# Rope products, their sum and the squares on VectorE instead of GpSimd, for all half batches but the first

## The chip, the cores and the metric

The kernel runs on one core of a Trainium2 chip. The metric is the device time of one execution in microseconds; lower is better. Times below are medians of executions. Profiles are single executions, recorded by the hardware profiler.

## The reference

Input `x` is 2 batches of 1024 tokens of 128 features. What is computed, cut to its core:

```
xn = layernorm(x)
s  = xn + global_latent_attn(rmsnorm(xn, norm1_w))     # 16 query heads, 4 key/value heads of 8
s  = s  + local_gqa_attn(rmsnorm(s, norm2_w))          # window of 32 tokens
g  = silu(moe(xn))                                     # 8 experts of 256, the best 4 of 8 weighted
out = x + s * g

# in both attentions:
q, k = rope(q), rope(k)                                # pairs (e, o): e*cos - o*sin, e*sin + o*cos
q, k = qk_norm(q), qk_norm(k)                          # x * rsqrt(mean(x*x) + eps), per head
probs = softmax(mask(q k^T / sqrt(8)));  o = probs v
```

The rotation keeps the length of each pair, so the kernel takes the squares for `qk_norm` from `q` and `k` before the rotation.

## The kernel before

Each of the five engines runs a program of its own, in order. A list made by `schedule()` (L76) gives the steps of all of them in one common order; each engine walks through the list and issues what it has to do for a step. Semaphores order the engines among each other. So an engine's queue is the order of the list, and a wait at its head holds all that stands behind it.

The tokens are worked in **half batches** of 512 (4 tiles of 128): `qh` 0 to 3 are those of the global attention (2 batches x 2 halves), 4 to 7 those of the local one. For each, the steps "Q" make queries, keys and values: statistics, norm, transposes on TensorE, projection, then

- `project0`, `project1`: VectorE scales the projection out of PSUM into `qk` (L1039) and `v` (L1041);
- `swap` and `squares`: VectorE multiplies the swapped pairs by the sines, the even elements in the one step and the odd ones in the other (L1053, 320 elements a partition each), and sums the squares per head (L1058);
- on GpSimd, at `project1`: the squares `sq = qk * qk` (L912; for `qh` 0 ScalarE does them, L784) and the product with the cosines `rot = qk * cos` (L916); at `squares`: the sum `rot = rot + rtmp` (L920). Each has 128 x 640 elements;
- `newton1`, `newton2`: VectorE makes the reciprocal root by small steps (L1062, L954 to L963);
- `rotate`, `split`, `copies`: VectorE scales `rot` (L1068), splits it into two fp16 parts (L1074, L1075) and copies them (L1079, L1080) into `stk`;
- `turn`: SyncE starts 4 transposing DMAs from `stk` to `qkT` (L411); for the local halves it then moves keys and values into blocks (`kz`, `vb`).

The stages. Until 27 us: loads, weights, and the whole of `qh` 0, whose transposed parts TensorE waits for before its first scores. From 27 to 211 us the global attention: 72 units "G" of scores (L584, with mask L582), exponentials on ScalarE (L802) and values (L597), with `qh` 1 to 5 and the router laid between the units by hand. Each finished query tile goes through a chain of short steps in one PSUM bank `M`: VectorE copies it (L1153), TensorE turns it (L606), VectorE normalises (L1129, L1130), TensorE turns back (L611), VectorE copies (L1136), TensorE projects (L615), VectorE adds the residual (L1141). The next tile's L606 waits for that L1141. The router ends with transposes (L564) and copies to `wT` (L1124) through one bank. From 211 us the FFN: for each of 64 pieces TensorE makes gate and up (L708) and down (L736), ScalarE the silu (L830), VectorE three instructions (L1183, L1192, L1195). `qh` 6 and 7 and the local attention are laid between the pieces.

GpSimd has other work in the same list: eight products "V" for the low parts of the gate and up weights (L931, waiting only for ScalarE's high parts), four clearings of the value blocks `vb` (L888, L890) and the band mask (L896 to L902, built in a part of `xsq`), all placed between units 12 and 33. VectorE uses `xsq` for the squares of the local statistics (L1017).

The helper `link` puts a semaphore on an instruction and makes its own engine wait for it, so that the next instruction sees the result.

Of the kernel before, what the change touches and what calls it, by code (L numbers as in the profile page):

```python
# [20 lines left out]
H, KVH, HD = 16, 4, 8  # L21
# [6 lines left out]
HEADS = H + KVH  # L28
# [32 lines left out]
HT = T // 2  # L61
# [103 lines left out]
def gated_attention_moe_kernel(nc, hidden, n1, n2, g_wq, g_kvd, g_ku, g_vu, g_wo, l_wq, l_wk, l_wv, l_wo,  # L165
                               r_w, r_b, gu_w, gu_b, dn_w, dn_b, c32, c16, out):
    fp32, fp16, i32 = mybir.dt.float32, mybir.dt.float16, mybir.dt.int32
    ALU = mybir.AluOpType
# [5 lines left out]
    with ctx:  # L174
# [679 lines left out]
        def _(pool):  # L854
# [49 lines left out]

            def qkv(qh, k):
                h, ph = qh % 2, STAGES[qh // 2][1]
                if k == "project1":
                    pool.wait_ge(s_pev, 2 * qh + 2)
                    if qh > 0:
                        pool.wait_ge(s_stk, qh)  # L910
                    if qh > 0:
                        nc.gpsimd.tensor_tensor(sq[:, :, :], qk[:, :, :], qk[:, :, :], ALU.mult).then_inc(s_sq, 1)  # L912
                    heads = lambda a: a[:, :, :].rearrange("p (t h) d -> p t h d", t=HT)
                    cos = rope[ph][:, h * HT * HD:(h + 1) * HT * HD].rearrange("p (t o d) -> p t o d", t=HT, o=1) \
                        .to_broadcast([128, HT, HEADS, HD])
                    nc.gpsimd.tensor_tensor(heads(rot), heads(qk), cos, ALU.mult).then_inc(s_cos, 1)  # L916
                if k == "squares":
                    pool.wait_ge(s_cos, qh + 1)
                    pool.wait_ge(s_sin, 2 * qh + 2)
                    nc.gpsimd.tensor_tensor(rot[:, :, :], rot[:, :, :], rtmp[:, :, :], ALU.add).then_inc(s_rot, 1)  # L920

            def global_step(u):
# [18 lines left out]
        def _(dve):  # L941
# [45 lines left out]
            def qkv(qh, k):  # L987
# [24 lines left out]
                if k == "stats" and ph == "l":  # L1012

                    s4 = xsq[:, :, :]
                    xx = x[:, b, h * HT:(h + 1) * HT, :]
                    dve.wait_ge(s_x1, b * T + (h + 1) * HT)
                    link(nc.vector.tensor_tensor(s4, xx, xx, ALU.mult))  # L1017
                    link(nc.vector.tensor_reduce(rs[:, qh % 2, 2, :], s4, AXX, ALU.add))
                    link(nc.vector.tensor_scalar(rs[:, qh % 2, 3, :], rs[:, qh % 2, 2, :], ROOT / D, ROOT * RMS_EPS, ALU.mult, ALU.add))
# [22 lines left out]
                                            r.rearrange("p (t o q) -> p t o q", o=1, q=1).to_broadcast([128, 2, KVH, HD]), ALU.mult) \  # L1042
                        .then_inc(s_pev, 1)
                if k in ("swap", "squares"):

                    w = 0 if k == "swap" else 1
                    if qh > 0 and w == 0:
                        dve.wait_ge(s_rot, qh)
                    dve.wait_ge(s_pev, 2 * qh + 2)
                    sin = rope[ph][:, (T + h * HT) * HD:(T + (h + 1) * HT) * HD].rearrange("p (t o d w) -> p t o d w", t=HT, o=1, w=2)  # L1050
                    q5 = qk[:, :, :].rearrange("p (t h) (d w) -> p t h d w", t=HT, w=2)
                    r5 = rtmp[:, :, :].rearrange("p (t h) (d w) -> p t h d w", t=HT, w=2)
                    nc.vector.tensor_tensor(r5[:, :, :, :, w], q5[:, :, :, :, 1 - w],  # L1053
                                            sin[:, :, :, :, w].to_broadcast([128, HT, HEADS, HD // 2]), ALU.mult).then_inc(s_sin, 1)
                if k == "squares":

                    dve.wait_ge(s_sq, qh + 1)
                    link(nc.vector.tensor_reduce(msq[:, :], sq[:, :, :], AXX, ALU.add))  # L1058
                if k == "newton1":

                    c = ROOT / (QKSCALE * QKSCALE)
                    link(nc.vector.tensor_scalar(msq[:, :], msq[:, :], c / HD, c * RMS_EPS, ALU.mult, ALU.add))  # L1062
                    rsqrt(rn[:, :], msq[:, :], HH, (0,))
# [205 lines left out]
```

## Time and profile before

| | us |
|---|---|
| median of 3 executions | 417.54 (416.35 to 418.79) |
| the profiled execution | 418.83 |
| its span, first to last instruction | 417.1 |
| TensorE busy in the span | 377.8 |
| VectorE busy | 307.8 |
| ScalarE busy | 247.5 |
| GpSimd busy | 63.1 |

A view of the timeline gives for each instruction its start, its length, engine, line, operation, tiles and shapes; "x8" is a run of eight merged into one row; in brackets stands the idle time of the engine just before it and what ended that. A length counts from the moment the engine takes up the instruction, so one that is kept from its operands shows a longer length than another of its shape. The views by form give the mean of all instructions of a line and shape. "PEclk" is the TensorE clock that was granted, as a share of 2.4 GHz. GpSimd's spans are rough.

### The profile page before, as it was taken

Reading aid. Unit: us, or ns where it says so; the run is one execution under the profiler, and the core shown is the slowest. Engines: PE = TensorE matmul, PEld = TensorE weight load, DVE = VectorE, ACT = ScalarE, POOL = GpSimd, SP = SyncE. Lnnn points to the kernel's source line nnn. Section 1 sums busy time; section 2 is a strip of 40 time slices with the busy share of each in tenths; the row PEclk is TensorE's granted clock in tenths of the full one; section 3 lists DMA queues with packets and bytes.
Section 4 is the critical chain, followed back from the end, with each engine's and each line's share of the span. In section 5 each row is a group of like instructions: output and inputs, shape, how many; then the busy total and the mean of one; then the engine's idle time right before and its main releaser. Section 6 shows DMA issues by size and latency. Waiting matters only on the chain.

```text
span 417.1 us, 6056 instructions
## 1 busy us (share of the span) xinstructions
PE 377.8 (91%) x2145; PEld 165.5 (40%) x2145; DVE 307.8 (74%) x695; ACT 247.5 (59%) x304; POOL 63.1 (15%) x94
## 2 busy tenths in 40 slices
PE   1987999879799999999999989999899999999993
PEld 0742324214222322322255445554444555545551
DVE  5878856983845596483379999789977797859773
ACT  1677887777657788789942626353453636373631
POOL 6306104761400120130003100021000000000000
PEclk9999999999959999999999999999999999999998
DMA  5920230040063002103200313302032240300000
GB/s 164 294 65 0 47 18 2 2 64 0 2 181 86 2 0 64 15 3 65 22 6 0 88 33 58 102 1 95 23 64 42 69 152 0 100 3 25 2 0 25
DMA packets 54127, 20.70 MB, mean 50 GB/s; under 512 B 40081, under 2 KB 49985, under 8 KB 54097
## 3 DMA queue, kind: packets, MB, share of 16 engines
q1 hardware_dynamic: 54096, 20.31, 20.8%
q8 instruction: 17, 0.28, 0.3%
q14 instruction: 14, 0.11, 0.1%
HBM read 13.16 MB, written 1.11 MB: 34 GB/s over the span
## 4 chain that ended last, share of the span: by engine, by line
PE 61%; DVE 23%; ACT 8%; issue 6%; DMA 1%; DVEq 0%; ACTq 0%
PE ps L708 13%; PE ps L597 12%; PE ps L736 8%; PE ps L584 7%; PE ps L582 4%; PE ps L542 3%; ACT P L802 3%; DVE P L1192 3%; DVE P L1183 2%; PE ps L668 2%; ACT L830 2%; PE ps L606 2%; DVE rtmp L1053 2%; PE ps L526 1%; DVE P L1195 1%
## 5 line engine op out<-in xcount | busy, mean ns | idle before, releaser
L802 ACT ACTIVATE P<-ps 128x1024 f32<-128x1024 f32 x144 | 139.5, 1023 | 40.1 <-PE ps L584 38.9
L830 ACT ACTIVATE P<-ps,gub 128x512 f32<-128x512 f32 x64 | 43.2, 686 | 64.2 <-PE ps L708 63.0
L597 PE MATMUL ps<-P,v 128*32 128x512 f32 x576 | 79.9, 629 | 0.0
L736 PE MATMUL ps<-P,dnT 128*128 128x512 f32 x128 | 65.7, 596 | 0.1
L1183 DVE TENSOR_SCALAR P<-ps,gub 128x512 f32<-128x512 f32 x64 | 47.7, 745 | 10.4 <-PE ps L708 10.4
L584 PE MATMUL ps<-qkT 32*128 32x512 f16 x288 | 50.3, 395 | 4.1 <-ACT P L802 2.8
L708 PE MATMUL ps<-xh,guh 128*128 128x512 f16 x128 | 48.7, 380 | 4.6 <-ACT P L830 4.4
L1192 DVE SCALAR_TENSOR_TENSOR P<-P,wb 128x512 f32<-128x512 f32 x64 | 46.1, 720 | 5.7 <-ACT P L830 5.4
L708 PE MATMUL ps<-xl,guh 128*128 128x512 f16 x128 | 48.5, 379 | 0.0
L708 PE MATMUL ps<-xh,gul 128*128 128x512 f16 x128 | 48.5, 379 | 0.0
L1195 DVE SCALAR_TENSOR_TENSOR P<-P 128x512 f32<-128x512 f32 x64 | 45.2, 707 | 2.2
L584 PEld LDWEIGHTS ps<-qkT 32*128 32x128 f16 x288 | 12.2, 91 | 67.0 <-ACT P L802 42.9
L912 POOL TENSOR_TENSOR sq<-qk 128x640 f32<-128x640 f32 x7 | 9.5, 1360 | 188.1 <-DVE v L1041 188.1
L736 PEld LDWEIGHTS ps<-P,dnT 128*128 128x128 f32 x128 | 23.8, 190 | 12.7 <-DVE P L1195 2.5
L1039 DVE TENSOR_TENSOR qk<-ps,rs 128x320 f32<-128x320 f32 x16 | 7.9, 491 | 18.4 <-PE ps L542 18.3
L708 PEld LDWEIGHTS ps<-xh,guh 128*128 128x128 f16 x128 | 12.6, 98 | 21.7 <-issue 9.2
L582 PE MATMUL ps<-yT,far 128*128 128x512 f16 x64 | 19.2, 382 | 1.7 <-ACT P L802 1.4
L813 ACT ACTIVATE P<-ps 128x512 f32<-128x512 f32 x32 | 17.4, 594 | 3.5 <-PE ps L651 3.4
L820 ACT ACTIVATE oT<-ps 128x512 f32<-128x512 f32 x8 | 4.8, 597 | 24.3 <-PE ps L673 24.3
L708 PEld LDWEIGHTS ps<-xh,gul 128*128 128x128 f16 x128 | 12.5, 98 | 15.1
L1153 DVE COPY oT<-ps 128x512 f32<-128x512 f32 x16 | 11.0, 687 | 9.9 <-PE ps L597 9.8
L708 PEld LDWEIGHTS ps<-xl,guh 128*128 128x128 f16 x128 | 12.5, 98 | 14.5 <-issue 10.3
(157 smaller groups left out, 498.4 us busy)
## 6 DMA issues: line engine op xcount, KB each, us to landing
wb<-combine_rows SPq DMA_DIRECT2D x8, 1024.0 KB, 5.8
P<-_L_ffn_gate_up_proj_dram SPq DMA_DIRECT2D x4, 512.0 KB, 6.7
xs<-in_L_attn_hidden_dram SPq DMA_DIRECT2D x4, 256.0 KB, 3.9
P<-in_L_ffn_down_proj_dram SPq DMA_DIRECT2D x1, 1024.0 KB
qkT<-stk SPq DMA_TRANSPOSE x32, 2.5
kz<-qkT SPq DMA_DIRECT2D x16, 32.0 KB, 2.0
vb<-v SPq DMA_DIRECT2D x32, 8.0 KB, 1.9
out_dram<-pair_gt SPq DMA_DIRECT2D x2, 256.0 KB, 2.3
```

The costliest lines, as they stand in the source:

```text
L542: last = nc.tensor.matmul((PR0, PR1)[i][:, j * PROJ:(j + 1) * PROJ], xT[:, (2 * i + j) * 128:(2 * i + j + 1) * 128], wproj[ph][:, :], star ...
L582: nc.tensor.matmul(PAIR[part][:, c * 512:(c + 1) * 512], far[:, :], queries, start=True, stop=False)
L584: last = nc.tensor.matmul(PAIR[part][:, (c % 2) * 512:(c % 2 + 1) * 512], kT[32 * c:32 * c + 32, b, kt * 128:(kt + 1) * 128], qT[32 * c:32 ...
L597: last = nc.tensor.matmul(OB[p % 2][32 * c:32 * c + 32, :], v[:, b, kt, c, :], P[:, u % 4, c * 512:(c + 1) * 512], start=first, stop=u in ...
L708: last = nc.tensor.matmul(RING[m % 3], w[:, 4 * e + quarter, :], src[:, b, x0:x0 + CH], start=(w, src) == (guh, xh), stop=w is gul)
L736: nc.tensor.matmul(Y, dnT[:, r, :], up[:, m % 4, :], start=False, stop=r == E * IT - 1).then_inc(s_dn, 1)
L802: nc.scalar.activation(P[:, u % 4, part * 1024:(part + 1) * 1024], PAIR[part], ACT.Exp, scale=EXP_SCALE).then_inc(s_ex, 1)
L813: nc.scalar.activation(local_p(lt)[:, 2 * half:2 * half + 2, :, :].rearrange("p a j q -> p (a j q)"), LS[n % 2], ACT.Exp, scale=EXP_SCALE) ...
L830: nc.scalar.activation(act_in[:, n % 4, :], RING[(2 * n) % 3], ACT.Silu, scale=ALPHA / ACC, bias=gub[:, e, i:i + 1]).then_inc(s_gs, 1)
L1183: nc.vector.tensor_scalar(up[:, n % 4, :], RING[(2 * n + 1) % 3], gub[:, e, IT + i:IT + i + 1], ACC * (1.0 + LIMIT), ALU.add, ALU.min).the ...
L1192: nc.vector.scalar_tensor_tensor(a, a, SILU_MAX, wb[:, r // IT, :], ALU.min, ALU.mult).then_inc(s_gw_, 1)
L1195: nc.vector.scalar_tensor_tensor(up[:, m % 4, :], up[:, m % 4, :], ACC * (1.0 - LIMIT), a, ALU.max, ALU.mult).then_inc(s_a, 1)
```

## The change

For `qh` 1 to 7 the squares, the product with the cosines and the sum move from GpSimd to VectorE. GpSimd does nothing any more for these half batches, and so passes over their steps without the waits for `s_pev`, `s_stk`, `s_cos` and `s_sin`. `qh` 0 stays as it is. VectorE does the cosine product in the step `swap` behind the sine product, the squares in the step `squares`, and the sum at the head of `newton1`. VectorE's wait for `s_rot` before it overwrites `rtmp` falls away. Since GpSimd's order no longer ties the band mask to the half batches, VectorE waits for `s_band` before it writes `xsq` in the statistics of the local halves.

```
 on GpSimd:
             def qkv(qh, k):
                 h, ph = qh % 2, STAGES[qh // 2][1]
+                if qh > 0:
+                    return
                 if k == "project1":
-                    pool.wait_ge(s_pev, 2 * qh + 2)
-                    if qh > 0:
-                        pool.wait_ge(s_stk, qh)
-                    if qh > 0:
-                        nc.gpsimd.tensor_tensor(sq[:, :, :], qk[:, :, :], qk[:, :, :], ALU.mult).then_inc(s_sq, 1)
+                    pool.wait_ge(s_pev, 2)
...
                     nc.gpsimd.tensor_tensor(heads(rot), heads(qk), cos, ALU.mult).then_inc(s_cos, 1)
                 if k == "squares":
-                    pool.wait_ge(s_cos, qh + 1)
-                    pool.wait_ge(s_sin, 2 * qh + 2)
+                    pool.wait_ge(s_cos, 1)
+                    pool.wait_ge(s_sin, 2)
                     nc.gpsimd.tensor_tensor(rot[:, :, :], rot[:, :, :], rtmp[:, :, :], ALU.add).then_inc(s_rot, 1)
 on VectorE:
                     dve.wait_ge(s_x1, b * T + (h + 1) * HT)
+                    dve.wait_ge(s_band, 4)
                     link(nc.vector.tensor_tensor(s4, xx, xx, ALU.mult))
...
                 if k in ("swap", "squares"):
-
                     w = 0 if k == "swap" else 1
-                    if qh > 0 and w == 0:
-                        dve.wait_ge(s_rot, qh)
                     dve.wait_ge(s_pev, 2 * qh + 2)
...
+                if k == "swap" and qh > 0:
+                    heads = lambda a: a[:, :, :].rearrange("p (t h) d -> p t h d", t=HT)
+                    cos = rope[ph][:, h * HT * HD:(h + 1) * HT * HD].rearrange("p (t o d) -> p t o d", t=HT, o=1) \
+                        .to_broadcast([128, HT, HEADS, HD])
+                    nc.vector.tensor_tensor(heads(rot), heads(qk), cos, ALU.mult).then_inc(s_cos, 1)
+                if k == "squares" and qh > 0:
+                    nc.vector.tensor_tensor(sq[:, :, :], qk[:, :, :], qk[:, :, :], ALU.mult).then_inc(s_sq, 1)
                 if k == "squares":
 
                     dve.wait_ge(s_sq, qh + 1)
                     link(nc.vector.tensor_reduce(msq[:, :], sq[:, :, :], AXX, ALU.add))
+                if k == "newton1" and qh > 0:
+                    dve.wait_ge(s_cos, qh + 1)
+                    dve.wait_ge(s_sin, 2 * qh + 2)
+                    nc.vector.tensor_tensor(rot[:, :, :], rot[:, :, :], rtmp[:, :, :], ALU.add).then_inc(s_rot, 1)
                 if k == "newton1":
```

## Rows read from the trace of the kernel before

**Rows 1.** The page: busy time per engine; the granted clock in 40 slices.

```profile
PE 377.8 (91%) x2145; PEld 165.5 (40%) x2145; DVE 307.8 (74%) x695; ACT 247.5 (59%) x304; POOL 63.1 (15%) x94
...
PEclk9999999999959999999999999999999999999998
```

**Rows 2.** Windows: stretch, length, each engine's busy us, granted clock, DMA.

```profile
92.00:96.00 4.00, 4.00 (x21) 1.17 (x17) 1.62 (x6) 2.96 (x3) 0.00 (x0) 0.57 0.12 28
113.00:123.00 10.00, 9.44 (x41) 1.89 (x41) 4.51 (x11) 4.84 (x5) 0.00 (x0) 0.50 0.49 135
219.00:245.00 26.00, 25.11 (x121) 13.17 (x120) 24.81 (x47) 11.17 (x16) 5.13 (x3) 1.00 0.14 41
270.00:300.00 30.00, 27.14 (x140) 14.91 (x139) 26.56 (x54) 12.49 (x18) 4.29 (x3) 1.00 0.10 36
```

**Rows 3.** TensorE's timeline: first scores, and four waits on VectorE.

```profile
27.09 0.60 PE L582 MATMUL ps<-yT,far 128*128 128x512 f16 x2 [0.23 <-DMA qkT<-stk]
...
78.39 0.66 PE L606 MATMUL ps<-k,oT 128*128 128x128 f32 x4 [1.29 <-DVE x L1141]
...
91.24 0.66 PE L606 MATMUL ps<-k,oT 128*128 128x128 f32 x4 [2.00 <-DVE x L1141]
...
113.56 1.01 PE L564 MATMUL ps<-k,cw 128*8 128x128 f32 x4 [2.63 <-DVE wT L1124]
...
297.42 0.71 PE L695 MATMUL ps<-wo_l,onT 128*128 128x128 f32 x4 [1.63 <-DVE onT L1169]
```

**Rows 4.** VectorE's groups by form: busy us, mean ns of one, idle before.

```profile
L1053 DVE TENSOR_TENSOR rtmp<-qk,k 128x320 f32<-128x320 f32 x16 | 16.7, 1057 | 0.3
...
L1068 DVE TENSOR_TENSOR rot<-rot,rn 128x640 f32<-128x640 f32 x8 | 6.5, 814 | 0.1
...
L1017 DVE TENSOR_TENSOR xsq<-x 128x512 f32<-128x512 f32 x4 | 2.7, 683 | 0.0
...
L957 DVE SCALAR_TENSOR_TENSOR rn<-ntmp,rn 128x80 f32<-128x80 f32 x8 | 1.9, 242 | 0.3
```

**Rows 5.** VectorE's timeline: held instructions, some with their neighbours left out.

```profile
68.57 1.62 DVE L1111 TENSOR_TENSOR pair_gt<-pair_gt,pair_eq 128x512 f32<-128x512 f32 x1
...
76.54 0.41 DVE L1062 TENSOR_SCALAR msq<-msq 128x80 f32<-128x80 f32 x1
...
79.07 1.08 DVE L963 SCALAR_TENSOR_TENSOR rn<-ntmp,rn 128x80 f32<-128x80 f32 x1
...
83.76 1.39 DVE L1079 COPY stk<-stk 128x512 f16<-128x512 f16 x1
...
87.19 1.12 DVE L1003 TENSOR_TENSOR rs<-rs,mv 128x4 f32<-128x4 f32 x1
...
108.99 0.98 DVE L1062 TENSOR_SCALAR msq<-msq 128x80 f32<-128x80 f32 x1
...
111.12 1.12 DVE L955 SCALAR_TENSOR_TENSOR ntmp<-rn 128x80 f32<-128x80 f32 x1
...
221.79 1.62 DVE L1195 SCALAR_TENSOR_TENSOR P<-P 128x512 f32<-128x512 f32 x1
...
282.90 1.34 DVE L1192 SCALAR_TENSOR_TENSOR P<-P,wb 128x512 f32<-128x512 f32 x1 [0.17 <-ACT P L830]
```

**Rows 6.** VectorE's timeline: the Newton chains of half batches 0 and 1.

```profile
18.39 1.00 DVE L1062 TENSOR_SCALAR msq<-msq 128x80 f32<-128x80 f32 x1
...
39.03 0.84 DVE L1062 TENSOR_SCALAR msq<-msq 128x80 f32<-128x80 f32 x1
...
41.80 1.25 DVE L963 SCALAR_TENSOR_TENSOR rn<-ntmp,rn 128x80 f32<-128x80 f32 x1
```

**Rows 7.** GpSimd's timeline: a clearing's begin, a low-weight product, two in a row.

```profile
39.30 0.52 POOL L888 MEMSET vb<- 128x512 f32 x1
...
41.80 1.16 POOL L931 TENSOR_TENSOR gul<-wb,guh 128x512 f16<-128x512 f32 x1
...
109.87 2.27 POOL L931 TENSOR_TENSOR gul<-wb,guh 128x512 f16<-128x512 f32 x2
```

## What I expect, and why

> **What bounds the kernel now.** I read the page's busy shares first: TensorE is at work for 91% of the span, VectorE for 74%, GpSimd for 15% [rows 1]. So the time is TensorE's work, plus the places where TensorE waits, plus the places where its clock is low. The chain of waits and TensorE's own timeline give these places. In the attention stage (27 to 211 us) three waits on VectorE stand out: before the head transposes at 78.39 (1.29 us) and 91.24 (2.00), both for a residual sum (L1141), and before the router transposes at 113.56 (2.63), for the first copy of `wT` (L1124) [rows 3]. Behind the second and the third the granted clock fell to its lower level (1.2 of 2.4 GHz): the mean is 0.57 over 92 to 96 us and 0.50 over 113 to 123 [rows 2]. This is where the 9s of the clock row break at its twelfth slice [rows 1]. TensorE works through those stretches at half rate, so they lost 4.0 x 0.43 = 1.7 us and 9.44 x 0.5 = 4.7 us.
>
> Why is VectorE late there? By form, the 16 rope products of L1053 take 1.06 us in the mean, though they have 320 elements and L1017 does 512 in 0.68 [rows 4]. The timeline shows the reason: when a two-input GpSimd product runs, VectorE's next instruction with SBUF operands only doesn't end until GpSimd's has. At 68.57 L1111 takes 1.62 us instead of 0.68, at 79.07 a small Newton step takes 1.08 instead of 0.24, at 87.19 a product of four elements takes 1.12 [rows 4, 5]. The change takes three such GpSimd products per half batch away, and what is left on GpSimd comes earlier.
>
> **What is added to VectorE.** Three instructions of 640 elements for each of seven half batches. The nearest row is L1068, the same shape with a broadcast operand: 0.81 us [rows 4]. L1017 scaled up, 0.68 x 640/512, gives 0.85; VectorE starts its next unlinked instruction a little before the last one ends, so 2.2 is a lower bound for the three and 2.6 an upper one. I take 3 x 0.81 = 2.43, 17 us in all. What counts is where they land.
>
> **Attention stage, half batches 2 and 3.** Ahead of the L1141 that ends the first wait, four instructions are held up now, from 68.57 (L1111) to 76.54 (L1062, 0.41) [rows 5]; over their free lengths they lose 0.94 + 1.24 + 0.87 + 0.22 = 3.27 us. All three new instructions come ahead of it too: 3.27 - 2.43 = 0.8 us earlier, of which 0.7 reaches TensorE. From there to the next L1141 three more are held, from 79.07 to 87.19, 0.84 + 1.10 + 0.96 = 2.9 us [rows 5], and nothing is added: the wait of 2.00 at 91.24 goes, and with it, I think, the 1.7 us of low clock. Before 113.56 VectorE waits for TensorE at 107, so only what lies behind counts: three held instructions, 108.99 to 111.12, lose 0.79 + 0.88 + 0.88 = 2.55 [rows 5]; squares and sum add 1.62; 0.9 us earlier. That leaves a wait of 1.7 of 2.63. A wait of 2.00 was followed by the low clock, one of 1.63 at 297.42 was not [rows 3]: it lies between, and nearer to the one without. I take the 4.7 us as gained, and keep the other case as a rival. What is late next there is TensorE itself, or ScalarE's exponentials. Sum: -0.7 - 2.0 - 0.9 = -3.6 of waits, -6.4 of clock.
>
> Half batches 1, 4 and 5: VectorE has idle time around them and TensorE does not wait for it in 4 and 5 (one wait of 0.4 aside); I cost them at nothing. That cover ends for half batch 1 if its parts are stacked over 2 us later than TensorE's own shift, when TensorE would stand before tile 4: bound 0 to +1.
>
> **The start, where GpSimd's other work goes.** GpSimd runs its steps in the order of the schedule, and the Q steps, whose waits held its queue, vanish for all later half batches. So right behind the first half batch's sum it runs on: four clearings of `vb` (2.5 us each, 39.30 to 41.80), the eight low-weight products (1.16 each) [rows 7], the band mask, one after the other, from 19.4 us to about 42 (19.4 + 4 x 2.5 + 8 x 1.16 = 38.7, and some 2.5 for the mask). Their inputs, ScalarE's high weights, are written in that order ahead of them. All this falls on VectorE's first chain (Newton, scale, split, stack), and the stacked parts are what TensorE waits for through a DMA at 27.09 [rows 3]. The order "sum, clear, low weights" was already run once, behind half batch 1, 20 us later: there L1062 (39.03) took 0.84, and the Newton step at 41.80 waited out the low-weight product, 1.25 instead of 0.24 [rows 6]. In the first chain L1062 already took 1.00 at 18.39, until the sum was over [rows 6]; the memset behind the sum kept it about 0.5 longer in the other case. The next low-weight product follows at once. Such a pair ran at 109.87 (2.27 for both) [rows 7], and the instruction between and the one after were both held (111.12: +0.88 [rows 5]). So +0.48 + 1.01 + 0.88 = **2.4 us** in the first chain. Upper bound: the third product just catches the copies, as L1079 at 83.76 (1.39 instead of 0.29) [rows 5]: 3.5. Lower bound: only one is met, 1.0. I take 2.4, since each term has its own row.
>
> What each would be by the Trainium skill ("SBUF — State Buffer", SBUF: two separate sides): VectorE instructions with two SBUF inputs are shut out only by a GpSimd instruction that reads SBUF, one-input ones in a fast mode by any. By that the clearing memsets leave most of the first chain alone, and the sum stays at 2.4; if memsets held them too, it would be about 2 us more. The trace agrees: beside the clearing the small steps keep 0.24.
>
> TensorE then stands 0.23 + 2.4 = 2.6 us before its first scores. Waits of 2.00 and 2.63 were each followed by the low clock [rows 2, 3], so I add one dip like the shorter one, **+1.7**; bounds 0 and 4.7.
>
> **FFN stage, half batches 6 and 7.** VectorE is at 24.81 of 26 us and at 26.56 of 30 here [rows 2]: nothing hides. Five of its instructions are held now, from 221.79 (L1195, 1.62) to 282.90 (L1192, 1.34), together 0.93 + 0.19 + 0.78 + 0.65 + 0.66 = 3.2 [rows 5]. Added: 2 x 2.43 = 4.9. Net **+1.7**, on the path since TensorE waits there for VectorE (1.63 at 297.42 [rows 3]). Bounds +0.5 and +4.9.
>
> The one new wait, of VectorE for the band mask before the statistics of half batch 4, costs nothing: the mask is done at about 38 us, that step comes after 120. The waits on VectorE's own results within a half batch cost one instruction's end each, inside the 0.81. The DMAs of each half batch (transposes, `kz`, `vb`) come behind its copies as before and move with them.
>
> **Sum** against the profiled execution (418.83 us, span 417.1): +2.4 + 1.7 - 3.6 - 6.4 + 1.7 = -4.2, so 414.6. That execution lies 1.3 above the median of the three; I set the forecast at **414.0**, between 414.6 and 413.3.
>
> **Rivals.** (a) The clock stays up at the start, as behind the 1.63 us wait: 1.7 less, 412.3. For it: TensorE is busy right up to that wait. Against: both longer waits of the trace. (b) The wait at 113.56, shortened to 1.7, still drops the clock: +4.7, 418.7. (c) Slower: the crowded start. The third low-weight product meets the copies (+1.1), and the clock stays down there as long as from 113 to 123, since the first units leave TensorE short gaps anyhow (+3.0 over my one dip), and (b) holds as well: 414.0 + 1.1 + 3.0 + 4.7 = 422.8. It decides from the point where the first scores begin later than 30 us at half clock. For it: every term has been seen once in this trace; against: all must come together. (d) GpSimd's work at the start does not hold the first chain (it meets gaps, or waits itself): -4.1, 409.9. (e) VectorE becomes the bound of the FFN stage with nothing given back: +4.9 instead of +1.7, 417.2. The Trainium skill ("Perfetto Trace Analysis", Optimizing Scalar/DVE Operations) speaks this way against the change: with a full VectorE, handing work to GpSimd may make sense. It says there too that the two share a port, so it may not help; the held rows bear out the second half more. That the change does not move what it says is no rival: the queues' orders follow from the code.
>
> **How the numbers follow.** Forecast 0.42, (a) 0.15, (b) 0.20, (c) 0.12, (d) 0.06, (e) 0.05. About 0.5% (2.1 us) is what a measurement can tell from no change: faster means below 415.4. That is the forecast, (a) and (d), 0.63, of which I move 0.03 to "same" for the forecast's upper edge. Same: (b), (e) and that, 0.28. Slower: (c), 0.12. The range leaves out (c) and half of (d): 410.0 to 419.5. The forecast's own range, with the bounds of the start and of the FFN stage, is 411.5 to 417.
>
> **What would show it.** L1053 at 0.48 each from half batch 1 on; GpSimd empty after 42 us; first scores at 29.5 instead of 27.09, with a low clock shortly after; no wait above 1 us near 91; a wait near 1.7 and a full clock near 113; VectorE 0.5 to 2 us later through both FFN half batches. The forecast is wrong if the clock falls where I keep it or the first chain is not held.

## The result, and the profile after

The changed kernel took 422.81 us in the median (420.52 to 423.43, 4 runs) beside 418.17 for the kernel before in the same group of runs (416.35 to 419.07): ratio 1.0125, 95% interval 1.0076 to 1.0173. I had forecast 414.0. In a later group of runs the same kernel took 420.59 (415.73 to 424.82, 12 runs) beside 417.72: ratio 1.0023, 0.9982 to 1.0064. The medians are 1.1% and 0.7% over those of before: slower in both groups, though the second interval includes no change. By how much differs from execution to execution, which is part of what follows. The ratios leave out executions over 1.5% above a kernel's fastest, three of these twelve among them; below I compare medians of all executions, which change by less than 0.9 us without them. The kernel before had 417.5 to 418.2 in the median beside every group of runs. The profiled execution took 422.88, its span 421.2, 4.1 us more than before.

The page of the kernel after: busy time per engine, and the granted clock in 40 slices of 10.5 us.

```profile
PE 381.7 (91%) x2145; PEld 166.6 (40%) x2145; DVE 306.0 (73%) x716; ACT 247.8 (59%) x304; POOL 30.2 (7%) x73
...
PEclk9995799999969999999999999999999999999999
```

GpSimd's work has halved and VectorE's total has not grown, although 21 instructions came to it: what it had lost while it was held, it got back [rows 1, 4]. By form (columns as in [rows 4]) the sine products went from 1.06 to 0.61 us, and the added instructions take 0.82:

```profile
L1048 DVE TENSOR_TENSOR rtmp<-qk,k 128x320 f32<-128x320 f32 x16 | 9.7, 614 | 0.1
...
L1054 DVE TENSOR_TENSOR rot<-qk,k 128x640 f32<-128x640 f32 x7 | 5.7, 816 | 0.0
```

The clock row has two breaks: the one near 120 us is still there (a 6), and a new one, a 5 and a 7, stands at 32 to 53 us.

TensorE's timeline after, the lines that answer to [rows 3]:

```profile
29.76 0.62 PE L582 MATMUL ps<-yT,far 128*128 128x512 f16 x2 [2.89 <-DMA qkT<-stk]
...
86.74 0.66 PE L606 MATMUL ps<-k,oT 128*128 128x128 f32 x4 [0.57 <-DVE x L1147]
...
97.52 0.65 PE L606 MATMUL ps<-k,oT 128*128 128x128 f32 x4
...
117.56 0.60 PE L564 MATMUL ps<-k,cw 128*8 128x128 f32 x4 [1.69 <-DVE wT L1130]
...
301.49 0.71 PE L695 MATMUL ps<-wo_l,onT 128*128 128x128 f32 x4 [2.23 <-DVE onT L1175]
```

Each line is the same work as in [rows 3]; the difference of the two starts is how far TensorE is behind. At the first scores it is 2.67 us behind, at the first residual wait 8.35, at the second 6.28, at `wT` 4.00, at the last 4.07. The waits shrank as forecast (1.29 to 0.57, 2.00 to none, 2.63 to 1.69), and yet TensorE loses another 6 us between 30 and 50. Its windows show where (columns as in [rows 2]):

```profile
30.00:47.00 17.00, 15.08 (x54) 4.83 (x56) 10.31 (x22) 7.69 (x8) 10.30 (x27) 0.51 0.14 29
92.00:96.00 4.00, 3.55 (x28) 0.99 (x26) 3.57 (x20) 4.00 (x5) 0.00 (x0) 1.00 0.41 92
118.00:126.00 8.00, 8.00 (x39) 1.61 (x38) 3.54 (x8) 4.97 (x5) 0.00 (x0) 0.57 0.50 144
221.50:247.50 26.00, 25.41 (x123) 13.55 (x123) 24.81 (x49) 11.34 (x16) 0.00 (x0) 1.00 0.13 41
```

TensorE is busy for 15 of the 17 us behind its first scores, with 54 matmuls, at a mean granted clock of 0.51, so nearly all at 1.2 GHz. The dip at 92 is gone, also further on, up to 118; behind the wait of 1.69 the clock still fell, for 6.8 us (10.2 before). In the FFN stage VectorE is as full as before.

(Where a length of low clock is given, here and below, it is summed from windows of half a microsecond.) VectorE's first chain, after, and then GpSimd beside it:

```profile
18.39 1.44 DVE L1068 TENSOR_SCALAR msq<-msq 128x80 f32<-128x80 f32 x1
...
21.76 0.24 DVE L960 SCALAR_TENSOR_TENSOR rn<-ntmp,rn 128x80 f32<-128x80 f32 x1
22.04 1.66 DVE L1074 TENSOR_TENSOR rot<-rot,rn 128x640 f32<-128x640 f32 x1
23.73 1.80 DVE L1080 CAST stk<-rot 128x640 f16<-128x640 f32 x1
```

```profile
17.78 1.54 POOL L917 TENSOR_TENSOR rot<-rot,rtmp 128x640 f32<-128x640 f32 x1 [0.50 <-DVE rtmp L1048]
19.25 0.52 POOL L888 MEMSET vb<- 128x512 f32 x1
...
21.76 2.96 POOL L928 TENSOR_TENSOR gul<-wb,guh 128x512 f16<-128x512 f32 x2
```

Right behind half batch 0's sum GpSimd goes on with a clearing and two low-weight products. L1068 is 0.44 longer than before (1.00 in [rows 6]), until the first memset is over. L1074 takes 1.66, against the 0.82 of the added instructions of its size, and L1080 1.80 (0.49 in a kernel in which no product runs beside it, e11 below): 0.84 and 1.31. Together with the 0.44 that is 2.6, nearly the whole delay of 2.67. Not all of the 1.31 is the second product's: that one ends at 24.7, and L1080 only at 25.53, some 0.3 later than its own 0.49 from there would give, beside the next clearing.

### The profile page after: what moved, and what is told of

It is laid out like the page before. It is cut to its first block, busy times and chain, and to the rows that moved or that the text cites. A ratio compares the mean times of both kernels' runs of the same rounds, so it can differ in the third digit from the quotient of the medians.

```text
span 421.2 us, 6047 instructions
## 1 busy us (share of the span) xinstructions
PE 381.7 (91%) x2145; PEld 166.6 (40%) x2145; DVE 306.0 (73%) x716; ACT 247.8 (59%) x304; POOL 30.2 (7%) x73
## 4 chain that ended last, share of the span: by engine, by line
PE 67%; DVE 16%; ACT 8%; issue 6%; DMA 1%; DVEq 0%; ACTq 0%
PE ps L708 14%; PE ps L597 13%; PE ps L736 9%; PE ps L584 9%; PE ps L582 4%; PE ps L542 4%; ACT P L802 4%; PE ps L668 3%; DVE P L1189 2%; DVE P L1198 2%; ACT L830 2%; PE ps L606 2%; PE ps L526 1%; ACT P L813 1%; ACT P L830 1%
## 5 line engine op out<-in xcount | busy, mean ns | idle before, releaser
L830 ACT ACTIVATE P<-ps,gub 128x512 f32<-128x512 f32 x64 | 43.2, 687 | 65.5 <-PE ps L708 64.3
L584 PE MATMUL ps<-qkT 32*128 32x512 f16 x288 | 51.6, 404 | 4.2 <-ACT P L802 2.9
L1198 DVE SCALAR_TENSOR_TENSOR P<-P,wb 128x512 f32<-128x512 f32 x64 | 43.7, 683 | 5.6 <-ACT P L830 5.2
L1201 DVE SCALAR_TENSOR_TENSOR P<-P 128x512 f32<-128x512 f32 x64 | 44.3, 692 | 2.2
L582 PE MATMUL ps<-yT,far 128*128 128x512 f16 x64 | 21.4, 420 | 4.4 <-DMA qkT<-stk 2.9
L1159 DVE COPY oT<-ps 128x512 f32<-128x512 f32 x16 | 11.0, 688 | 10.7 <-PE ps L597 10.5
L1135 DVE RECIPROCAL rec<-ps 128x16 f32<-128x16 f32 x16 | 4.1, 255 | 20.2 <-PE ps L606 20.2
L708 PEld LDWEIGHTS ps<-xh,gul 128*128 128x128 f16 x128 | 12.5, 98 | 15.1
```

The costliest lines, as they stand in the source:

```text
L582: nc.tensor.matmul(PAIR[part][:, c * 512:(c + 1) * 512], far[:, :], queries, start=True, stop=False)
L584: last = nc.tensor.matmul(PAIR[part][:, (c % 2) * 512:(c % 2 + 1) * 512], kT[32 * c:32 * c + 32, b, kt * 128:(kt + 1) * 128], qT[32 * c:32 ...
L708: last = nc.tensor.matmul(RING[m % 3], w[:, 4 * e + quarter, :], src[:, b, x0:x0 + CH], start=(w, src) == (guh, xh), stop=w is gul)
L830: nc.scalar.activation(act_in[:, n % 4, :], RING[(2 * n) % 3], ACT.Silu, scale=ALPHA / ACC, bias=gub[:, e, i:i + 1]).then_inc(s_gs, 1)
L1198: nc.vector.scalar_tensor_tensor(a, a, SILU_MAX, wb[:, r // IT, :], ALU.min, ALU.mult).then_inc(s_gw_, 1)
L1201: nc.vector.scalar_tensor_tensor(up[:, m % 4, :], up[:, m % 4, :], ACC * (1.0 - LIMIT), a, ALU.max, ALU.mult).then_inc(s_a, 1)
```

## The experiments

**Is it the crowded start?** e1_waits_kept: GpSimd does none of the moved arithmetic, but keeps the waits, so that its other work starts as late as before.

```diff
                 if qh > 0:
+                    if k == "project1":
+                        pool.wait_ge(s_pev, 2 * qh + 2)
+                        pool.wait_ge(s_stk, qh)
+                    if k == "squares":
+                        pool.wait_ge(s_sin, 2 * qh + 2)
                     return
```

> The changed kernel, but GpSimd keeps its waits for half batches 1 to 7 (on the projection, the stacked parts, the sine products), without the work. So the arithmetic stays on VectorE and the low-weight products, clearings and mask stay at their old times. Theory A (the loss is GpSimd's other work running ahead into the start: 2.7 us later scores and 6.4 us from the low clock behind them): first scores at 27.1 us, no low clock before 50, and some of the held VectorE instructions come back at 70 to 93 and 110; 414 to 418. Theory B (the loss is the 17 us of added work on VectorE): still 421 to 423.

Measured: 419.59 (415.23 to 421.54, 10 runs), ratio 1.0028 (0.9983 to 1.0074). TensorE's first scores and the three waits:

```profile
27.10 0.60 PE L582 MATMUL ps<-yT,far 128*128 128x512 f16 x2 [0.23 <-DMA qkT<-stk]
...
79.23 0.66 PE L606 MATMUL ps<-k,oT 128*128 128x128 f32 x4 [2.19 <-DVE x L1152]
91.70 1.12 PE L606 MATMUL ps<-k,oT 128*128 128x128 f32 x4 [1.61 <-DVE x L1152]
113.99 0.60 PE L564 MATMUL ps<-k,cw 128*8 128x128 f32 x4 [2.65 <-DVE wT L1135]
```

A miss, between the bands of the two theories. The start is as before and the clock full there, but the waits of the attention stage are back, together 6.4 us (5.9 before). So moving the arithmetic alone takes nothing away from these waits: what is left to have shrunk them in the changed kernel is that GpSimd's clearings and low-weight products no longer run at 70 to 115 us. That was not how I had divided it; e3 tests it from the other side.

e2_one_wait: the changed kernel, with one wait put back, so that GpSimd goes on once half batch 0 is stacked.

```diff
+                if qh == 1 and k == "project1":
+                    pool.wait_ge(s_stk, 1)
                 if qh > 0:
                     return
```

> The changed kernel with one wait more: GpSimd goes on to its other work only when half batch 0 is stacked (24.6 us). Theory A: first scores at 27.1, full clock, and the later stages as in the changed kernel: 422.9 - 9.1 = 413.8, bounds 412.5 to 416 since the low-weight products now meet half batch 1. Theory B: 421 to 423.

Measured: 414.61 (411.30 to 416.83, 10 runs), ratio 0.9937 (0.9891 to 0.9984). First scores at 27.09, waits of 0.57 and 1.69 as in the changed kernel. One new wait: 2.10 us at 53.44 for half batch 1, on which the crowd now falls, and a dip of 3.4 us behind it. With this one wait the change would have been a small gain.

```profile
53.44 1.03 PE L582 MATMUL ps<-yT,far 128*128 128x512 f16 x2 [2.10 <-DMA qkT<-stk]
...
112.10 0.60 PE L564 MATMUL ps<-k,cw 128*8 128x128 f32 x4 [1.69 <-DVE wT L1132]
```

```profile
108.00:118.00 10.00, 8.31 (x60) 2.43 (x59) 7.81 (x19) 7.77 (x9) 0.00 (x0) 1.00 0.14 42
```

The window matters below: behind the same wait of 1.69 the clock stayed up here.

e3_before_early is the reverse: the kernel before, all arithmetic on GpSimd, but its clearings, low weights and mask pulled up to right behind half batch 0's sum.

```diff
                     nc.gpsimd.tensor_tensor(rot[:, :, :], rot[:, :, :], rtmp[:, :, :], ALU.add).then_inc(s_rot, 1)
+                if k == "squares" and qh == 0:
+                    for kind, *args in SCHEDULE:
+                        ...   # clear_v_blocks, band_mask, low_weights in the order of the schedule
```

> The kernel before, the squares, products and sums still on GpSimd, only GpSimd's other work (clearings, low-weight products, mask) pulled ahead to right behind the first sum, as it runs in the changed kernel. Theory A: the start loses the same 9.1 us (first scores at 29.8, clock at half for some 15 us); against it the low-weight products no longer hold VectorE at 71 to 93 and at 110, some 3 us; 421 to 426. Theory B: 415 to 418.5.

Measured: 414.30 (413.83 to 418.07, 10 runs), ratio 0.9958 (0.9914 to 1.0001): a miss. The start was as expected, the wait before the first scores 2.90; the low clock behind it was 6.8 us instead of 17:

```profile
29.77 1.03 PE L582 MATMUL ps<-yT,far 128*128 128x512 f16 x2 [2.90 <-DMA qkT<-stk]
```

```profile
29.50:36.50 7.00, 6.73 (x20) 1.81 (x20) 4.28 (x12) 3.70 (x4) 5.77 (x22) 0.51 0.36 74
```

And the later waits came down further than in the changed kernel (0.26 near 83, none near 91, 0.87 near 113), with the arithmetic still on GpSimd. Both halves of the miss matter: behind the same wait TensorE lost 2.9 us here by the low clock and 6.46 in the changed kernel, and the relief at 70 to 115 is not the moved products.

**Is it the clock?** e4_more_keep_busy: the changed kernel, but TensorE fills its wait before the first scores with 21 instead of 8 of the matmuls of no use that the kernel already issues there.

```diff
-KEPT_BUSY = 8
+KEPT_BUSY = 21
```

> The changed kernel with 21 in place of 8 matmuls of no use ahead of the first scores (13 x 0.22 = 2.8 us more), which fill TensorE's wait. Theory A, clock part: scores still begin at 29.8, the clock stays at its upper level, and 6.4 of the 9.1 us come back: 416 to 417.5. If the clock's fall has another cause, or costs nothing because ScalarE is late there anyway: 422 to 423.

Measured: 416.11 (413.84 to 417.32, 10 runs), ratio 0.9968 (0.9927 to 1.0009).

```profile
24.99 4.70 PE L503 MATMUL ps<-guh,far 128*128 128x512 f16 x21
29.77 0.61 PE L582 MATMUL ps<-yT,far 128*128 128x512 f16 x2
```

```profile
30.00:47.00 17.00, 14.14 (x89) 4.53 (x88) 14.32 (x31) 12.89 (x14) 12.36 (x27) 1.00 0.17 29
```

The first scores come as late as in the changed kernel, but TensorE does not stand before them, and the 17 us behind them have the full clock and 89 matmuls instead of 54. Nothing else was touched: the low clock follows from TensorE's standing, and 4.5 us (420.59, the larger sample, less 416.11) are its price in the median. It is not one profile alone: the mean granted clock of all ten executions is 0.989 to 0.999, that of the changed kernel 0.963 to 0.994.

e12_before_chain_longer asks it from the other side: the kernel before, with VectorE's last split of half batch 0 done four times (the result is the same), so that the first chain is longer without any crowd.

```diff
-                    link(nc.vector.tensor_tensor(stk[:, :, 3, :], rot[:, :, :], stk[:, :, 0, :], ALU.subtract))
+                    for _ in range(4 if qh == 0 else 1):
+                        link(nc.vector.tensor_tensor(stk[:, :, 3, :], rot[:, :, :], stk[:, :, 0, :], ALU.subtract))
```

> The kernel before with the last split of half batch 0's parts (about 0.85 us) done four times instead of once on VectorE, so that its first chain is some 2.5 us longer with nothing new on GpSimd. Theory A (TensorE's longer wait before the first scores is what lowers the clock, whoever makes it longer): first scores at about 29.6 us, low clock behind them for 3 to 17 us, so 418 + 2.5 + 1 to 6.5 less the 0.2 to 0.8 that later waits give back: 420.5 to 425. Rival B (the low clock needs GpSimd's crowding of the first units as well): the clock stays full there and the time is 418 + 2.5 less up to 1.5, 419 to 420.5.

Measured: 420.95 (419.01 to 428.11, 12 runs), ratio 1.0072 (1.0039 to 1.0105). First scores at 29.67 behind a wait of 2.80; the clock is low from 30 to 34:

```profile
30.00:34.00 4.00, 4.00 (x16) 1.40 (x14) 1.64 (x6) 2.13 (x3) 0.00 (x0) 0.57 0.50 112
```

So the wait brings the low clock, whoever makes it. All six profiles with a wait of 2.5 to 2.9 us there (the changed kernel twice, e3, e12, e13, e14) have it from 29.5 to 31 us on; the ten others, with at most 0.7 us of waiting there or with matmuls in its place, have none from 27 to 34. In this profile it was short.

e11_weights_wait: which part of GpSimd's crowd holds the chain? The changed kernel, its low-weight products only once half batch 0 is stacked, the clearings still early.

```diff
+                if n == 0:
+                    pool.wait_ge(s_stk, 1)
                 pool.wait_ge(s_te, n + 1)
```

> The changed kernel, but GpSimd's low-weight products wait until half batch 0 is stacked; the clearings and the mask still come right behind half batch 0's sum. Theory A (two-input GpSimd products hold VectorE's chain, the memset only the one instruction queued behind it): first scores at about 27.6 us, half a microsecond later than before instead of 2.67, a full clock from 30 to 48 us, a time of 413 to 415. Rival B (the clearings hold the chain as much as the products): first scores at 28.5 or later, the low clock in part of the executions, 416 to 421.

Measured: 417.36 (414.37 to 421.49, 12 runs), ratio 0.9996 (0.9961 to 1.0031).

```profile
18.39 1.45 DVE L1070 TENSOR_SCALAR msq<-msq 128x80 f32<-128x80 f32 x1
...
22.04 0.82 DVE L1076 TENSOR_TENSOR rot<-rot,rn 128x640 f32<-128x640 f32 x1
22.90 0.49 DVE L1082 CAST stk<-rot 128x640 f16<-128x640 f32 x1
```

```profile
27.54 0.61 PE L582 MATMUL ps<-yT,far 128*128 128x512 f16 x2 [0.67 <-DMA qkT<-stk]
...
30.51 0.63 PE L526 MATMUL ps<-k,x 128*128 128x128 f32 x4 [1.18 <-DVE gub L980]
```

On the chain, theory A is right: the clearings cost 0.45 us, the two products the other 2.2. The time is a miss, 2.4 us over the band: the products now meet the next thing VectorE does, two of its steps take 1.0 instead of 0.17 us at 25.30 and 26.35, TensorE waits 1.18 for `gub`, and the clock is low from 36.5 to 40 all the same (whether by these waits is not shown; see e7). The crowd moved on by one place.

**Where is the better place?** e5_after_again is the changed kernel once more, unaltered, beside the next three.

> The changed kernel, unaltered, a second time. Theory A: the shift of the first scores (29.8 us) is the same in every run; what differs is how long the clock stays low behind it (16.6 us in the first profile, 6.7 us in that of the kernel before with the early work, whose start is the same to 0.1 us). So the times spread over some 414 to 424. If the long low clock belongs to the changed kernel itself (VectorE's added work for half batch 1), it is there again in the profile and all times lie at 420 to 424.

Measured: 420.59, as told above. Its profile has the same 17 us of low clock behind the first scores. Time and mean granted clock of the span go together: four executions with a clock of 0.990 to 0.994 took 415.7 to 417.9, eight with 0.963 to 0.978 took 420.5 to 424.8. With two levels of the clock, a mean of 0.990 leaves 2 x 0.010 x 416 = 8 us of low clock in the whole span, so those four can't have had the 17 us. The kernel before spreads with its clock too, beside them from 413.6 (0.995) to 420.2 (0.975). At the upper end of both, 0.990 to 0.995, the change costs 2 to 3 us: 415.7 to 417.9 beside 413.6 to 414.9.

e6_work_later: the changed kernel, with GpSimd's clearings and mask behind half batch 1's projection and its low weights behind half batch 1's stacking.

```diff
+                if qh == 1 and k == "squares":
+                    pool.wait_ge(s_pev, 4)
+                    other_work()        # clearings, mask; then pool.wait_ge(s_stk, 2) and the low weights
                 if qh > 0:
                     return
```

> The changed kernel with GpSimd's other work put where neither the start nor half batch 1 is touched: clearings and mask once half batch 1 is projected, low-weight products once it is stacked (47 us). Theory A: first scores at 27.1, no wait at 53 (2.1 us with the one wait at 24.6 us), waits of about 0.6 and 1.7 us for VectorE before the head and the router transposes; 411 to 414.

Measured: 412.60 (411.07 to 415.48, 6 runs), ratio 0.9879 (0.9834 to 0.9924). First scores at 27.1, no low clock before 109, then 6.8 us behind the wait of 1.69:

```profile
108.43 0.60 PE L564 MATMUL ps<-k,cw 128*8 128x128 f32 x4 [1.69 <-DVE wT L1135]
```

The same instructions at another time: 8.0 us less than the changed kernel on the same chip.

e7_before_work_later: the same place, with all arithmetic on GpSimd as before (other_work() behind half batch 1's sum).

> The kernel before, its squares, products and sums on GpSimd, with GpSimd's other work put behind half batch 1 in the same way. Theory A2 (what the change gains at 70 to 115 us comes from the low-weight products leaving that stretch, and the moved arithmetic by itself is a loss): 409 to 412, 1 to 3 us below e6. Theory C (the moved arithmetic itself gains there): 1 to 3 us above e6.

Measured: 415.11 (412.81 to 417.02, 12 runs), ratio 0.9955 (0.9924 to 0.9986): a miss. The waits near 83 and 113 are 0.27 and 0.88, shorter than in e6 as expected, but half batch 1's chain, its products on GpSimd again, is done later, the low weights begin at 51.98 instead of 46.92, and TensorE has two new waits for VectorE, with a dip of 3.4 us behind them at 65.5:

```profile
62.79 0.66 PE L526 MATMUL ps<-k,x 128*128 128x128 f32 x4 [1.32 <-DVE x L1013]
64.32 0.49 PE L615 MATMUL ps<-wo_g,onT 128*128 128x128 f32 x2 [0.87 <-DVE onT L1140]
```

A second dip of 3.4 us, at 34.5, stands ahead of both. The windows, e7 and then e6:

```profile
34.50:38.50 4.00, 3.42 (x13) 0.55 (x14) 3.87 (x3) 2.38 (x3) 3.50 (x3) 0.57 0.00 0
```

```profile
34.00:39.00 5.00, 3.81 (x28) 0.80 (x28) 4.90 (x10) 3.98 (x5) 3.67 (x19) 1.00 0.00 0
```

Up to 35 us TensorE has the same work at the same times in both, with the same waits (0.71 and 1.20 the longest). So a short low clock can come here without a new wait; what brought it is not shown.

e8_ffn_on_gpsimd goes back to e6 and returns half batches 6 and 7 to GpSimd (the old branch for every `qh` not in `ON_DVE = (1, 2, 3, 4, 5)`):

> As e6, but half batches 6 and 7 keep squares, products and sums on GpSimd as before. This isolates the term of the FFN stage (1.7 us forecast, 1.3 read from the two profiles): 1.0 to 1.7 us below e6, with the wait for VectorE before the local projection 0.9 us shorter. If TensorE hides it: equal to e6 within 0.5.

Measured: 411.60 (410.03 to 412.73, 6 runs), ratio 0.9854 (0.9811 to 0.9897). 1.0 us less than e6, with the two groups of six overlapping. The profiles are clearer: TensorE's lead over e6 grows from 0.4 to 2.2 us across the stage, as its waits of 1.18 and 2.23 for the local attention come down to 0.31 and 1.62. That is the FFN term. Then e9_only_qh1_on_dve, the same with `ON_DVE = (1,)`:

> Only half batch 1 does its three products on VectorE; half batches 2 to 7 keep them on GpSimd, as in the kernel before. GpSimd's clearings, mask and low-weight products stand behind half batch 1's projection and stacking, as in e6_work_later and e8_ffn_on_gpsimd. Theory A (the arithmetic on VectorE is a loss wherever VectorE is late; what helped the middle of the attention stage is that GpSimd's other work no longer falls there): the waits near 78 and near 108 go down from 0.57 and 1.69 us to about 0.27 and 0.87, a wait of about 0.4 comes back near 144, and the time is 0.5 to 1.5 us under that of e8_ffn_on_gpsimd: 410 to 411.5. Rival B (VectorE free of GpSimd's products runs faster, and that is worth more than the work added): the two waits get longer than 0.57 and 1.69, and the time is 1 us or more over e8_ffn_on_gpsimd: 412.5 to 414.

Measured: 408.69 (408.64 to 410.16, 6 runs), ratio 0.9792 (0.9752 to 0.9832). Better than theory A's band, which had not counted the clock:

```profile
107.31 0.60 PE L565 MATMUL ps<-k,cw 128*8 128x128 f32 x4 [0.87 <-DVE wT L1142]
138.62 0.65 PE L607 MATMUL ps<-k,oT 128*128 128x128 f32 x4 [0.42 <-DVE x L1159]
```

```profile
PEclk9999999999999999999999999999999999999997
```

With the products of half batches 2 to 7 back on GpSimd the wait for `wT` is 0.87 instead of 1.69, and no dip follows it. It is 3.9 us under e6: what the moved arithmetic of half batches 2 to 7 costs. From e7 it differs in half batch 1 alone, which also lets GpSimd's other work begin 5.0 us earlier, and is 6.4 us under it: with GpSimd's other work in this place, that one belongs on VectorE. e10_wT_first also lets VectorE make the copies of `wT` ahead of the half batch's step in the same slot:

```diff
-        place(turn, one_by_one(R(b, "wT0")))
+        for i, step in enumerate(R(b, "wT0")):
+            between[turn + i].insert(0, step)
```

> As e9_only_qh1_on_dve, and VectorE makes the copies of wT that the router transposes wait for ahead of the half batch's step in the same slot, not behind it. If the wait before the router transposes is all that lowers the clock there: that wait (1.69 in e8_ffn_on_gpsimd) goes, the low clock behind it (3.4 us) goes with it, and the time is 1.5 to 3 us under e9_only_qh1_on_dve. If the half batch's chain, now later by these copies, makes the next wait on VectorE longer by as much, the time stays within 1 us of it.

Measured: 407.78 (407.73 to 409.25, 6 runs), ratio 0.9769 (0.9733 to 0.9805). The wait is gone; its own length, 0.9 us, was all there was to win, less than expected, since e9 had no dip left behind it in its profile. This is the best kernel of the study, 2.3% faster than the one before.

**How long is the low clock?** Left open was why it lasted 17 us in the changed kernel and 3.4 to 7 in e3 and e12. e13_crowded_qh1_gpsimd and e14_crowded_qh1_dve have the crowded start of e3; in e13 only half batch 1 stays on GpSimd (`ON_DVE = (2, 3, 4, 5, 6, 7)`), in e14 only half batch 1 goes to VectorE (`ON_DVE = (1,)`).

> The changed kernel with its crowded start (GpSimd's clearings, mask and low-weight products right behind half batch 0's sum), but half batch 1 keeps its three products on GpSimd. First scores at 29.8 us as in the changed kernel under every theory. Theory A (the length of the low clock is set by what happens up to about 37 us, where the kernels are still alike, and so differs by execution): low clock behind 30 us for 3.4 to 17 us, a part of the executions near 415 to 417 and a part near 420 to 422, as in the changed kernel. Rival B (half batch 1's products on VectorE at 41 to 47 us lengthen it): no execution has more than some 7 us of low clock there, and all lie at 414 to 418.

Measured: 421.13 (416.67 to 424.81, 12 runs), ratio 1.0082 (1.0034 to 1.0129).

> The same crowded start, but only half batch 1 does its three products on VectorE, the later ones on GpSimd as before. First scores at 29.8 us. Theory A: two groups of executions as in e13_crowded_qh1_gpsimd, the group with the short low clock near 411.5 to 414, the one with the long low clock 3 to 5.5 us above it. Rival B: most executions have the long low clock (17 us), 416 to 419. Against the changed kernel the later products on GpSimd should give 3 to 5 us under either: the waits near 78 and 112 at 0.3 and 0.9 us, the FFN stage about 1 us shorter.

Measured: 416.59 (412.73 to 418.11, 12 runs), ratio 0.9972 (0.9932 to 1.0011). The windows, e13 and then e14:

```profile
30.00:33.50 3.50, 3.50 (x12) 1.26 (x12) 3.31 (x10) 2.05 (x2) 2.96 (x11) 0.51 0.52 109
```

```profile
31.00:45.00 14.00, 11.85 (x41) 4.39 (x40) 8.22 (x15) 7.30 (x8) 9.78 (x24) 0.51 0.14 25
```

Rival B as it was stated is out. e13, with half batch 1 on GpSimd, should have stayed at 414 to 418, and nine of its twelve executions took 419.6 or more. e3, also with half batch 1 on GpSimd, has three of ten executions at 417.4 to 418.1 with a mean clock of 0.975 to 0.977, beside 0.987 in the profiled one: 8 to 10 us more of low clock. And e14, with it on VectorE, falls into two groups, five executions at 412.7 to 414.1 (mean clock 0.986 to 0.994) and seven at 416.6 to 418.1 (0.975 to 0.982). A mean of 0.993 leaves 2 x 0.007 x 412 = 5.8 us of low clock in the whole span, less than half of the 13.7 that the profiled execution has in this stretch alone. So the length differs from execution to execution of one kernel. That the upper groups owe it to this stretch is shown where a profile caught it (the changed kernel twice, e14 once), not for e3 and e13; the profiled execution of e13 has 3.4 us here, behind a wait of 2.52. e14 and e9 differ only in where GpSimd's other work stands: in the profiles e14 reaches the `wT` wait at 115.31, e9 at 107.31. Of these 8.0 us the later first scores are 2.67; 5.33 lie in the 13.7 us of low clock.

## Why the prediction was wrong

Signed by the profile, against the kernel before: +2.67 at the start, +6.46 for the clock behind it, -0.78, -2.07 and -0.94 for the three waits, -1.34 for the clock at 92, -1.13 for the one at 113, -0.08 from there to 188, +1.28 in the FFN stage; together +4.07, as TensorE stands behind in its last stages. The forecast had -4.2. Each is the change of TensorE's delay across the place, less the wait that changed there.

- **Low clock at the start: the step that failed.** I added "one dip like the shorter one", 1.7 with bounds 0 and 4.7; it took 6.46, beyond the bound. I had two dips in the trace, of 3.4 and 10.2 us, both in stretches in which TensorE works on nearly without a gap [rows 2], and took the shorter for a first wait in a stretch where, as I wrote under rival (c), the first units leave it short gaps. The mechanism was right (e4, e12), its size was not: 4.8 of the 8.3 us.
- **Clock at 113: failed as well.** I set the point between waits that drop the clock and those that do not by two rows, 2.00 and 1.63, and put 1.7 on the side without. The wait came out at 1.69 and the clock fell: -1.13 instead of -4.7. There is no such point in the length of the wait alone. Of the eight profiles with this wait at 1.68 or 1.69, six have a low clock behind it, of 6.8 or 3.4 us, and e2 and e13 have none. Of the eight with a wait of 2.23 or 2.24 before the local projection (301.49 in the first profile of the changed kernel, which has none), three have 3.4 us. Nor is the length fixed: behind the same 2.63 it was 10.2 us in the kernel before and 6.8 in e12, so part of the -1.13 is what differs between executions. Rival (b), with 4.7, was nearer to the 3.6 that are missing here than the forecast was. In e9 the wait is 0.87 and no dip follows.
- **The waits: right sizes, wrong cause.** -0.78, -2.07, -0.94 against -0.7, -2.0, -0.9. But I worked them out as "the change takes three such GpSimd products per half batch away" against 2.43 us added. e1 has those products away and waits of 2.19, 1.61 and 2.65; e3 and e9 have them in place (e9 from half batch 2 on) and waits of some 0.3, none and 0.87. What goes with the waits is GpSimd's other work, which the change let run ahead. The held rows showed that VectorE was held, not by which product. GpSimd's rows of the kernel before say it for the three holds ahead of the second wait, from 79.07 to 87.19 [rows 5]:

```profile
78.87 1.19 POOL L931 TENSOR_TENSOR gul<-wb,guh 128x512 f16<-128x512 f32 x1
...
82.79 1.74 POOL L931 TENSOR_TENSOR gul<-wb,guh 128x512 f16<-128x512 f32 x1
...
87.14 1.15 POOL L931 TENSOR_TENSOR gul<-wb,guh 128x512 f16<-128x512 f32 x1
```

All 2.9 us of them, and two of the three holds before 113.56, 1.76 of 2.55 us [rows 5, 7], stand beside low-weight products, which the change does not take away. The half sentence "what is left on GpSimd comes earlier" had the cause, and nothing was worked out from it.
- **The start's delay: right size, other instructions.** 2.67 against 2.4. The step behind the memset was right (+0.44 against +0.48). The two products then met L1074 and L1080, not the Newton step and its neighbour; that their sum came out alike is in part luck. I had weighed a rule here of the Trainium skill ("SBUF — State Buffer", SBUF: two separate sides), that memsets shut out only one-input instructions in a fast mode: the trace agrees, with L1068 held until the memset's end and the steps with two inputs at 0.24 us beside the later ones.
- **FFN: right.** +1.28 against +1.7, and in e8 the waits behind it shrink again.
- **Sign and range.** Rival (c) had 422.8 for the crowded start, by a sum in which the low clock was 4.7 and the third product met the copies; the low clock was longer and the product came just behind them (27.57). So that its sum met the 422.81 of the first group to 0.01 is luck; the second group of the same kernel had 420.59. That it came out slower is not: the crowded start and the clock behind it were the cause. It had 0.12, because "all must come together". Yet its first two terms hung on one cause, TensorE's standing before the first scores, and (b) held in most profiles.

What the change consists of can now be told apart, step by step from the kernel before to the changed one. GpSimd's other work at 34 to 56 us instead of 39 to 112, with half batch 1's products on VectorE, is worth 8.9 us (before to e9). The products of half batches 2 to 7 on VectorE then cost 3.9 (e9 to e6), and the place right behind half batch 0's sum 8.0 (e6 to the changed kernel). That these add up to +3.0 follows from taking the steps one behind the other; the change itself measured +2.9 and +4.6. In the other order the two costs come out alike, 7.9 for the place (e9 to e14) and 4.0 for the products (e14 to the changed kernel). But they are not the same beside everything: with the crowded start half batch 1's products gain nothing on VectorE (e3 at 414.30, e14 at 416.59), against 6.4 in the later place (e7 to e9), and those of half batches 2 to 7 cost 6.8 from e3 to e13. These medians mix executions with short and with long low clocks.

What stays open is what decides how long the low clock at the start lasts, and why a short one can come there without a new wait (e7).

## What to carry to other kernels

When a step is taken off an in-order queue, its waits go too: list what stands behind them in that queue, find the time to which it runs ahead, and read there which chain it meets; here that cost 8 us, twice what the arithmetic moved for half batches 2 to 7 did. To see what a wait owes to the moved work and what to its neighbours, move the one without the other (keep the waits, or shift the neighbours) before trusting held rows. And price a new wait of TensorE at the start of a stage with the clock behind it, as a range: here waits of 2.5 to 2.9 us cost 1.5 us (e12, e13) to 6.5 us more by it.

## What the runs showed of the hardware

- The same wait of 2.8 to 2.9 us before the first scores was followed by 3.4 (e12), 6.8 (e3), 13.7 (e14) and 17.1 us (changed kernel, twice) of low clock, and other executions of the same kernels had less or more by their mean clock, although TensorE is busy for the first 6.7 of 7 us in e3 and 15.1 of 17 in the changed kernel. The start of such a stretch says little of its end.
- A low microsecond cost less than the half that the two levels suggest: 6.46 us in 17.1, 5.33 in 13.7, 1.53 in 3.4 (e12), so 0.38 to 0.45 each. Part of the difference is that the waits of 0.71 and 1.20 us inside the stretch are the same at either clock.
- The length of a wait did not settle whether the clock fell behind it. Waits of 1.61 (e1, at 91.70) and 2.10 us (e2, at 53.44) were followed by 3.4 us of low clock, one of 2.19 (e1, at 79.23) by none; the wait of 1.69 before `wT` was in six profiles of eight, that of 2.23 to 2.24 in the FFN stage in three of eight.
- GpSimd's two-input products and VectorE's instructions with SBUF operands take turns: two products in a row hold two VectorE instructions, one each, for 0.84 and 1.31 us (changed kernel; some 0.3 of the second beside the next clearing), the second of these products takes 1.74 us instead of 1.15, and where the chain is spared, they hold the instructions behind it (e11).
